# Convolutional attention block on one Trainium2 core: stage seams reordered, context quarters taken two at a time

## The chip, the cores and the metric

The kernel runs on one core of a Trainium2 chip. The core has five engines, each with its own strictly ordered instruction stream: TensorE (PE, matrix products), VectorE (DVE), ScalarE (ACT), GpSimd (POOL) and SyncE (SP, which issues transfers here). They meet only at semaphores that the program writes out by hand. The metric is the device time of one execution in microseconds (us).

## What is computed

The input holds 2 images of 512 channels and 4096 positions. Each is normalised by groups of 16 channels, passes one attention layer over its positions, and is added to the result:

```python
g_vec = mean(softmax(xf, axis=2) * xf, axis=2)        # one number per channel
kv_in = concatenate([broadcast(g_vec), xf], axis=1)   # 1024 channels
q = proj(proj(xf, q_w1), q_w2)                        # proj: 1x1 conv, affine, ReLU
k = proj(proj(kv_in, k_w1), k_w2)
v = proj(kv_in, v_w)                                  # q, k, v: 256 channels
attn = softmax(q.T @ k / sqrt(256), axis=-1)          # 4096 x 4096
x = x + proj(ctx(attn, v), o_w)                       # xf is the group-normalised x
```

All numbers are 32-bit. Products run in a reduced 32-bit form, so every operand is held as a high part and a low remainder, and a product is hi·hi + lo·hi + hi·lo.

## The kernel before

**Stages of an image.** (1) Statistics: VectorE's sums per channel, two small TensorE products that average over groups (`group_means` L994, `group_variances` L1001), then `coefficients`. (2) Queries: eight blocks of 512 positions; a block's `q1` is 24 matmuls of 512 columns (2 outputs by 4 channel groups by 3 products), `q2` 12. High parts of x and of the weights come from ScalarE and GpSimd (`x_high_block`, `x_high_rest`, `q1_weights_high`), low parts from VectorE (`x_low_block` L1073, `q_weights_low` L1088, `q1_low` L1095). Beside them ScalarE's exponentials and VectorE's sums (`global_exp`, `global_sum` L1157) make g_vec. (3) Keys and values: `k1` of block 0, then small products with g_vec (`glob_ready`, from which VectorE makes the biases k_bias and v_bias), then `values_k2` and `k1` for the blocks in turn. Their weights need `input_weights_low` (w_lo, L1164) and `keys_weights_low` (L1171). (4) Attention: 32 tiles of 128 queries.

**An attention tile.** TensorE's `next_scores` makes the scores of the *next* tile (48 matmuls, eight key blocks), which VectorE copies into the buffer probs with a running maximum (L1192) while ScalarE afterwards takes four exponentials (L682), a quarter of 1024 keys each. VectorE transposes the quarters within blocks of 32 (L1205), SP moves each by four transfers into pt_raw (L454), which finishes the transposition. ScalarE casts pt_raw to pt_hi (L690) and GpSimd subtracts it from pt_raw to give pt_lo (L315). Then TensorE's `context` (L909) adds, for each quarter c, eight high products (pt_hi by both parts of v, 512 columns, L918) and eight low ones (pt_lo by v's high part, 256 columns, L922) into one bank. pt_hi and pt_lo have three places for four quarters: quarter 3 takes the place of quarter 0 and waits for the low products of quarter 0 (`pv_done`). probs has five chunks: quarters are transposed one chunk down, so the score copies of the next tile wait for the transfers of this one.

**Four tiles form a block.** `step_project` runs a block's first tile and puts the output projection of the block before (24 matmuls, `project_out`) between its quarters. ScalarE's relu (L711) fills y_out or y_last, `add_residual` adds x (GpSimd, L270), SP stores. The residual x comes into x_res, which has two halves, so outputs 2 and 3 get theirs after outputs 0 and 1 are stored.

**Seams.** Between image 0 and image 1, `last_step` does the last tile of image 0 with the group statistics of image 1 in its gaps, then `q1` of image 1's first block, with `turn_context` and the projection around it. In both images the statistics of x, the weights' parts and the first blocks come ahead of any large product.

What sets the order is the order of each engine's code alone. On PE's last step of an image:

```python
pe.wait_ge(wq_split, (b + 2) * NC)
q1(b + 1, 0, x_hi, x_lo, range(0, 1))
turn_context(t, g * NC, TPB - 1)
q1(b + 1, 0, x_hi, x_lo, range(1, NO))
for co in range(NC):
    project_out(g, co)
```

## Time and profile before

| what | value |
|---|---|
| runs | 1965.58, 1966.88, 1970.52 us; median 1966.88 |
| the profiled execution | 1970.8 us, its span 1968.9 us |
| PE busy | 1894.3 us, 96% of the span |
| VectorE, GpSimd, ScalarE busy | 1180.2, 915.1, 896.6 us |
| where PE idles | 75 us: the start, and seams between stages |
| image 0, image 1 | about 0 to 994 us, 994 to 1969 us |
| first scores of image 0, of image 1 | 238.6 us, 1198.5 us |

The profile is one execution. Its page gives busy time per engine and the costliest lines; the trace behind it gives each instruction with its start, its length, the idle time ahead of it and what ended that. The granted clock (PEclk) is the share of TensorE's full speed that the chip granted.

### The profile page before, as it was taken

The numbers are of one execution on the slowest core, as the hardware profiler recorded it, in microseconds if no ns is written. First come the engines' busy times: TensorE is split into PE (matmuls) and PEld (weight loads), VectorE is DVE, ScalarE is ACT, GpSimd is POOL, SyncE is SP. The second block draws the span as 40 slices with busy tenths as digits, with TensorE's granted clock in tenths as the row PEclk, the third lists the DMA queues.
The fourth block names the chain that finished last, engine by engine and source line by source line (L and its number), as shares of the span: only waits on it lengthen the run. The fifth ranks groups of instructions, "written<-read, shape, count | busy, mean of one in ns | idle before, by whom it ended". The sixth has DMA issues, their size and how long they took to land.

```text
span 1968.9 us, 31014 instructions
## 1 busy us (share of the span) xinstructions
PE 1894.3 (96%) x9656; PEld 1607.6 (82%) x9656; DVE 1180.2 (60%) x2269; ACT 896.6 (46%) x1334; POOL 915.1 (46%) x528
## 2 busy tenths in 40 slices
PE   2989999999999999999979999999999999999998
PEld 1778888888888888888867888888888888888886
DVE  7976675565656565565669667555455555555552
ACT  1754344444344444444458444444434444444443
POOL 1535434444443444444465562454545344444344
PEclk9999999999999999999999999999999999999999
DMA  6122155555454545555762222554444444444443
GB/s 243 43 86 73 50 123 129 132 122 140 105 144 101 144 112 140 121 139 127 215 210 69 92 80 46 118 131 108 126 112 117 107 123 101 123 115 119 119 120 104
DMA packets 223147, 232.75 MB, mean 118 GB/s; under 512 B 21504, under 2 KB 189696, under 8 KB 223104
## 3 DMA queue, kind: packets, MB, share of 16 engines
q1 hardware_dynamic: 223104, 232.23, 44.8%
q8 instruction: 21, 0.34, 0.1%
q14 instruction: 22, 0.18, 0.0%
HBM read 72.76 MB, written 25.17 MB: 50 GB/s over the span
## 4 chain that ended last, share of the span: by engine, by line
PE 85%; DVE 7%; issue 3%; SPq 2%; DMA 2%; POOL 1%; ACT 1%; POOLq 0%; DVEq 0%; ACTq 0%
PE ps L849 51%; PE ps L918 22%; PE ps L922 11%; DVE e_img L1157 1%; SPq L454 1%; DVE x_lo L1073 1%; DVE x_lo_odd L1073 1%; DVE h_lo L1095 1%; DMA x_img<-in_x_dram 1%; PE ps L932 1%; DVE max_part L1328 1%; SPq L396 0%; POOL pt_lo L315 0%; DMA w_raw<-in_w_proj_dram 0%; DMA pt_raw<-probs 0%
## 5 line engine op out<-in xcount | busy, mean ns | idle before, releaser
L315 POOL TENSOR_TENSOR pt_lo<-pt_raw,pt_hi 128x1024 fp32r<-128x1024 f32 x256 | 619.6, 2436 | 781.4 <-ACT pt_hi L690 781.2
L1192 DVE TENSOR_SCALAR_CACHE_REDUCE probs<-ps 128x512 f32<-128x512 f32 x512 | 350.9, 690 | 510.9 <-PE ps L849 502.6
L918 PE MATMUL ps<-v_hl,pt_hi 128*128 128x512 f32 x2048 | 517.9, 395 | 2.0 <-ACT pt_hi L690 2.0
L918 PEld LDWEIGHTS ps<-v_hl,pt_hi 128*128 128x128 f32 x2048 | 368.6, 189 | 69.4 <-ACT pt_hi L690 2.4
L690 ACT CAST pt_hi<-pt_raw 128x1024 fp32r<-128x1024 f32 x256 | 267.3, 1044 | 326.9 <-DMA pt_raw<-probs 311.3
L849 PE MATMUL ps<-k_hi,q_hi 128*128 128x512 f32 x1024 | 399.5, 390 | 0.5 <-DVE probs L1192 0.5
L849 PE MATMUL ps<-k_lo,q_hi 128*128 128x512 f32 x1024 | 398.9, 390 | 0.0
L849 PE MATMUL ps<-k_hi,q_lo 128*128 128x512 f32 x1024 | 398.6, 389 | 0.0
L1205 DVE STREAM_TRANSPOSE probs<-probs 128x1024 f32<-128x1024 f32 x248 | 308.9, 1246 | 112.6 <-ACT probs L682 99.3
L682 ACT ACTIVATE probs<-probs,neg_max 128x1024 f32<-128x1024 f32 x256 | 292.3, 1144 | 41.7 <-DVE neg_max L1217 41.7
L922 PEld LDWEIGHTS ps<-v_hl,pt_lo 128*128 128x128 f32 x2048 | 279.0, 190 | 21.9 <-POOL pt_lo L315 2.1
L922 PE MATMUL ps<-v_hl,pt_lo 128*128 128x256 f32 x2048 | 285.9, 282 | 0.7 <-POOL pt_lo L315 0.7
L704 ACT CAST ct_hi<-ps 128x256 fp32r<-128x256 f32 x64 | 23.8, 372 | 443.5 <-PE ps L932 443.5
L849 PEld LDWEIGHTS ps<-k_hi,q_hi 128*128 128x128 f32 x1024 | 192.4, 188 | 40.6 <-DVE probs L1192 2.1
L849 PEld LDWEIGHTS ps<-k_hi,q_lo 128*128 128x128 f32 x1024 | 192.3, 188 | 40.4
L849 PEld LDWEIGHTS ps<-k_lo,q_hi 128*128 128x128 f32 x1024 | 192.4, 188 | 38.1
L299 POOL TENSOR_SCALAR x_blk<-x_blk,neg_mean,unit 128x256 f32<-128x256 f32 x112 | 78.5, 714 | 100.1 <-DMA x_blk<-in_x_dram 100.1
L270 POOL TENSOR_TENSOR y_out<-y_out,x_res 128x512 f32<-128x512 f32 x60 | 79.6, 1337 | 40.9 <-ACT y_out L711 40.7
L1243 DVE TENSOR_TENSOR q_lo<-q_raw,q_hi 128x256 fp32r<-128x256 f32 x64 | 71.7, 1123 | 7.1 <-ACT q_hi L676 7.1
L849 PE MATMUL ps<-w_hi,x_hi 128*128 128x256 f32 x256 | 72.7, 284 | 0.0
L849 PE MATMUL ps<-w_lo,x_hi 128*128 128x256 f32 x256 | 72.4, 283 | 0.0
L849 PE MATMUL ps<-w_hi,x_lo 128*128 128x256 f32 x256 | 72.4, 283 | 0.0
(145 smaller groups left out, 2176.3 us busy)
## 6 DMA issues: line engine op xcount, KB each, us to landing
pt_raw<-probs SPq DMA_DIRECT2D x1000, 128.0 KB, 2.7
x_res<-in_x_dram SPq DMA_DIRECT2D x96, 256.0 KB, 3.3
x_img<-in_x_dram SPq DMA_DIRECT2D x16, 1024.0 KB, 12.1
out_dram<-y_out SPq DMA_DIRECT2D x60, 256.0 KB, 2.7
x_blk<-in_x_dram SPq DMA_DIRECT2D x28, 512.0 KB, 3.8
q_scratch<-lin SPq DMA_DIRECT2D x32, 256.0 KB, 2.1
q_raw<-q_scratch SPq DMA_DIRECT2D x64, 128.0 KB, 2.5
pt_raw<-turned_first SPq DMA_DIRECT2D x24, 128.0 KB, 2.7
```

What stands on the lines that cost most here:

```text
L270: nc.gpsimd.tensor_tensor(row, row, x_res[:, co % 2], ALU.add)\
L299: last = nc.gpsimd.tensor_scalar(x_blk[:, c, cols], x_blk[:, c, cols], neg_mean[:, c:c + 1], unit[:], ALU.add, ALU.mult)
L315: nc.gpsimd.tensor_tensor(pt_lo[:, at].rearrange("p m (a j) -> p m a j", a=NQ), pt_raw[:, c].rearrange("p a m j -> p m a j"), pt_hi[:, at] ...
L682: nc.scalar.activation(probs[:, c + 1], probs[:, c + 1], ACT.Exp, bias=neg_max[:, parity:parity + 1], accum_out=row_sums[:, parity, c:c + ...
L690: nc.scalar.copy(pt_hi[:, place(c, last)].rearrange("p m (a j) -> p m a j", a=NQ), pt_raw[:, c].rearrange("p a m j -> p m a j")).then_inc( ...
L849: last = nc.tensor.matmul(out_ap, w, m, start=(k == 0), stop=(k == n - 1))
L918: nc.tensor.matmul(bank, pt_hi[:, at, k], v_hl[:, m], start=(m == 0), stop=False)
L922: last = nc.tensor.matmul(bank[:, 0:TC], pt_lo[:, at, k], v_hl[:, m, 0:TC], start=False, stop=(m == NT - 1))
L1073: last = nc.vector.scalar_tensor_tensor(out=lo[:, c], in0=x_img[:, c, key_cols(block)], scalar=neg_mean[:, c:c + 1], in1=hi[:, c].bitcast( ...
L1192: nc.vector.tensor_scalar(score_cols(j), ps[:, S_BANK + j % RING_S], SCALE, None, ALU.mult, ALU.max, accum_out=blk_max[:, j:j + 1]).then_i ...
L1205: nc.vector.transpose(probs[:, c].rearrange("p (r m j) -> p r m j", r=NQ, m=KT), probs[:, c + 1].rearrange("p (m r j) -> p r m j", r=NQ, m ...
L1243: nc.vector.tensor_tensor(q_lo[:, slot], q_raw[:, slot], q_hi[:, slot].bitcast(F32), ALU.subtract)\
```

## The change

**Start.** Blocks 0 and 7 of image 0 are loaded in four quarters by channel group, each with its own semaphore, and VectorE's sums wait per quarter. The constants come ahead of block 7, the value affine after the query weights. VectorE makes the weights' low parts ahead of x's. `q1` of the first block becomes `q1_first` (the 16 matmuls with high x, waiting per channel group) and `q1_first_low` (the 8 with low x).

**Seam to keys and values.** `k1` of block 0 waits per channel group for the weights' parts (`k1_first`), whose last group VectorE makes before its last sums; the keys' second weights are split after g_vec. The values of tile 0 come ahead of the products with g_vec, those of tiles 1 to 3 and `k2` right behind them.

**First attention tile of an image.** ScalarE casts quarter 3 ahead of the next tile's exponentials rather than after two of them.

**Attention loop.** In all tiles but an image's first and last, `context_pair` takes two quarters' high products, then their low ones. In `step_project` the projections stand between and after the pairs.

**Between the images.** `q1_first` and `q1_first_low` as at the start, with the context's turn between them. ScalarE casts the first query layer's weights ahead of the second's, and takes the first query relus ahead of the projection's. VectorE finishes the last context before x's low part.

**End.** The last image's residuals are added by VectorE, and x for outputs 2 and 3 is loaded early into a chunk of probs (`x_end`).

```diff
+QUARTERED = (0, NBLK - 1)
...
+        def x_end(co):
+            return probs[:, NCH, (co - 2) * BLK:(co - 1) * BLK]
...
+                pool.wait_ge(vaff_in, 16)
...
-                for co in range(NC):
-                    add_residual(b * NBLK + NBLK - 1, co, True)
+                    for co in range(NC):
+                        add_residual(b * NBLK + NBLK - 1, co, True)
...
+            def load_quarters(n):
+                for c in range(NC):
+                    sp.dma_start(x_img[:, c, key_cols(n)], x[0, c, :, key_cols(n)]).then_inc(quarter_in(n, c), 16)
...
+            def load_end(b, blk, co):
+                sp.dma_start(x_end(co), x[b, co, :, blk * BLK:(blk + 1) * BLK]).then_inc(x_end_in[co - 2], 16)
...
+                else:
+                    sp.wait_ge(turned, START + (b + 1) * (NT * NCH))
+                    load_end(b, blk, 2)
+                    load_end(b, blk, 3)
...
-            for n in range(NBLK):
+            load_quarters(0)
+            for n in range(1, NBLK - 1):
                 load_block(0, n)
             sp.dma_start(aff[:], affine).then_inc(const_in, 16)
-            sp.dma_start(vaff[:], v_affine).then_inc(const_in, 16)
             sp.dma_start(ident[:], ident_in).then_inc(const_in, 16)
             sp.dma_start(group_mean[:], group_in).then_inc(const_in, 16)
+            load_quarters(NBLK - 1)
             load_weights(slice(0, NWQ), wq_in)
+            sp.dma_start(vaff[:], v_affine).then_inc(vaff_in, 16)
             load_weights(slice(NWQ, NW), wkv_in)
...
+                if first:
+                    pt_high(t, 3)
                 exponential(t + 1, (i + 1) % 2, 0)
                 exponential(t + 1, (i + 1) % 2, 1)
-                pt_high(t, 3)
+                if not first:
+                    pt_high(t, 3)
...
                     deviation(b + 1)
-                    q2_weights_high(b + 1)
+                    act.wait_ge(wq_in, b * 16 + 32)
+                    act.wait_ge(pv_done, START + (b + 1) * (NT * NCH) - (NCH - SPLIT_CHUNKS))
                     q1_weights_high(b + 1)
                 ctx_part_out(t, 1)
+                if more_images:
+                    q2_weights_high(b + 1)
                 ct_high(t, g * NC, TPB - 1)
                 if more_images:
                     act.wait_ge(img_ready, b * NBLK + NBLK + 2)
                     act.wait_ge(pv_done, START + (b + 1) * (NT * NCH))
                     x_high_block(b + 1, 1, 1, x_hi_odd)
+                    finish_q1(b + 1, 0)
                 for co in range(NC):
                     project_out(g, co, True)
...
-                    finish_q1(b, n - 1)
+                    if n > 1:
+                        finish_q1(b, n - 1)
...
                 global_exp(b, NPAIR - 1, 2)
+                global_exp(b, NPAIR - 1, 3)
                 finish_q2(b, NBLK - 2)
-                global_exp(b, NPAIR - 1, 3)
                 pair_scales(b)
                 finish_q2(b, NBLK - 1)
...
+            finish_q1(0, 0)
...
+            def q1_first(b):
+
+                for oc in range(NO):
+                    pe.wait_ge(q1_out, START + results(b, 0, oc) + 1 - NO)
+                    cols = slice(oc * P, (oc + 1) * P)
+                    for c in range(NC):
+                        if oc == 0 and c == 0:
+                            pe.wait_ge(xh_ready, q_half(b, 0, 0) + 2)
+                        elif oc == 0:
+                            pe.wait_ge(xh_half, b * Q_STEPS * (NC - 1) + c)
+                        if oc == 0:
+                            pe.wait_ge(wq_split, b * NC + c + 1)
+                        nc.tensor.matmul(ps[:, oc], wq_hi[:, WQ1 + c, cols], x_hi[:, c], start=(c == 0), stop=False)
+                        nc.tensor.matmul(ps[:, oc], wq_lo[:, WQ1 + c, cols], x_hi[:, c], start=False, stop=False)
+
+            def q1_first_low(b):
+                pe.wait_ge(xl_ready, START + q_half(b, 0, 1) + 1)
+                for oc in range(NO):
+                    cols = slice(oc * P, (oc + 1) * P)
+                    for c in range(NC):
+                        last = nc.tensor.matmul(ps[:, oc], wq_hi[:, WQ1 + c, cols], x_lo[:, c], start=False,
+                                                stop=(c == NC - 1))
+                    last.then_inc(q1_ready, 1)
...
+            def k1_first(b):
+                pe.wait_ge(xl_ready, START + kv_half(b, 0, 1) + 1)
+                for oc in range(NO):
+                    pe.wait_ge(q1_out, START + results(b, NBLK - 1, oc) + 1)
+                    cols = slice(oc * P, (oc + 1) * P)
+                    for c in range(NC):
+                        pe.wait_ge(wkv_split, b * (NC + 1) + c + 1)
+                        nc.tensor.matmul(ps[:, oc], w_hi[:, WK1 + c, cols], x_hi[:, c], start=(c == 0), stop=False)
+                        nc.tensor.matmul(ps[:, oc], w_lo[:, WK1 + c, cols], x_hi[:, c], start=False, stop=False)
+                        last = nc.tensor.matmul(ps[:, oc], w_hi[:, WK1 + c, cols], x_lo[:, c], start=False,
+                                                stop=(c == NC - 1))
+                    last.then_inc(k1_ready, 1)
...
+            def context_pair(t, parity, pair):
+                if pair == 0:
+                    pe.wait_ge(ctx_ready, START + t + 1 - RING_CTX)
+                bank = ps[:, CTX_BANK + parity]
+                for c in pair * 2, pair * 2 + 1:
+                    pe.wait_ge(pt_hi_done, t * NCH + max(c, 1) + 1)
+                    for k in range(KT):
+                        m = c * KT + k
+                        nc.tensor.matmul(bank, pt_hi[:, place(c), k], v_hl[:, m], start=(m == 0), stop=False)
+                for c in pair * 2, pair * 2 + 1:
+                    pe.wait_ge(pt_split, START + t * NCH + max(c, 1) + 1)
+                    for k in range(KT):
+                        m = c * KT + k
+                        last = nc.tensor.matmul(bank[:, 0:TC], pt_lo[:, place(c), k], v_hl[:, m, 0:TC],
+                                                start=False, stop=(m == NT - 1))
+                    last.then_inc(pv_done, 1)
...
-                for c in range(NCH):
-                    context(g * TPB + i, i % 2, c, first=first)
+                if first:
+                    for c in range(NCH):
+                        context(g * TPB + i, i % 2, c, first=True)
+                else:
+                    for pair in range(NCH // 2):
+                        context_pair(g * TPB + i, i % 2, pair)
...
-                for c in range(NCH):
-                    context(g * TPB, 0, c)
-                    if c == 1:
-                        project_out(g - 1, 0)
-                        project_out(g - 1, 1)
+                context_pair(g * TPB, 0, 0)
+                project_out(g - 1, 0)
+                project_out(g - 1, 1)
+                context_pair(g * TPB, 0, 1)
                 project_out(g - 1, 2)
...
-                    pe.wait_ge(wq_split, (b + 2) * NC)
-                    q1(b + 1, 0, x_hi, x_lo, range(0, 1))
+                    q1_first(b + 1)
                 turn_context(t, g * NC, TPB - 1)
                 if more_images:
-                    q1(b + 1, 0, x_hi, x_lo, range(1, NO))
+                    q1_first_low(b + 1)
                 for co in range(NC):
...
-                pe.wait_ge(wkv_split, (b + 1) * (NC + 1))
-                k1(b, 0, True)
+                k1_first(b)
                 q2(b, NBLK - 1)
+                values(b * NBLK, 0)
...
+                pe.wait_ge(q2_out, START + results(b, NBLK, 0))
...
-                with pe.Fori(0, NBLK - 1) as blk:
+                for u in range(1, TPB):
+                    values(b * NBLK, u)
+                pe.wait_ge(glob_done, b + 1)
+                values_k2(b, 0, TPB)
+                k1(b, 1)
+                with pe.Fori(1, NBLK - 1) as blk:
                     values_k2(b, blk)
-                    k1(b, blk + 1, False)
+                    k1(b, blk + 1)
                 values_k2(b, NBLK - 1)
...
-            pe.wait_ge(wq_split, NC)
-            q1(0, 0, x_hi, x_lo)
+            q1_first(0)
+            q1_first_low(0)
...
                     q_weights_low(b + 1)
+                finish_context(t, 1)
+                if more_images:
                     x_low_block(b + 1, 0, 0, x_hi, x_lo)
-                finish_context(t, 1)
                 ct_low(t, TPB - 1)
                 if more_images:
                     dve.wait_ge(img_ready, b * NBLK + NBLK + 2)
                     x_low_block(b + 1, 1, 1, x_hi_odd, x_lo_odd)
+                else:
+                    for co in range(NC):
+                        add_residual((b + 1) * NBLK - 1, co)
+
+            def add_residual(g, co):
+                row = out_row(co, True)
+                dve.wait_ge(o_relu, START + g * NC + co + 1)
+                if co < 2:
+                    dve.wait_ge(x_res_in[co], g * (16 * NC // 2) + 16)
+                else:
+                    dve.wait_ge(x_end_in[co - 2], 16)
+                nc.vector.tensor_tensor(row, row, x_res[:, co] if co < 2 else x_end(co), ALU.add).then_inc(y_ready, 1)
...
+                    if n == NBLK - 1:
+                        input_weights_low(b, NC - 1)
                     global_sum(b, pair, c)
                     global_sum(b, pair, c + 1)
-                    if n >= NBLK - NC:
+                    if NBLK - NC <= n < NBLK - 1:
                         input_weights_low(b, n - NBLK + NC)
-                    if n == NBLK - 1:
-                        keys_weights_low(b)
-                        pair_exponents(b)
                 q1_low(b, NBLK - 1)
+                pair_exponents(b)
                 global_sum(b, NPAIR - 1, 2)
                 global_sum(b, NPAIR - 1, 3)
...
+                keys_weights_low(b)
                 dve.wait_ge(glob_ready, b + 1)
...
-                dve.wait_ge(img_in[n], 16)
+                if n not in QUARTERED:
+                    dve.wait_ge(img_in[n], 16)
                 for c in range(NC):
+                    if n in QUARTERED:
+                        dve.wait_ge(quarter_in(n, c), 16)
                     last = nc.vector.bn_stats(bn_part[:, c, n], x_img[:, c, key_cols(n)])
...
             coefficients(0)
+            q_weights_low(0)
             x_low_block(0, 0, 0, x_hi, x_lo)
-            q_weights_low(0)
             x_low_block(0, 1, 1, x_hi_odd, x_lo_odd)
```

TensorE in a tile of the attention loop: the turn of the tile before (ctx_row), then the context products. Before:

```order
L932 MATMUL ps<-ident,ctx_row 128x128 x2
L913 ISA
L918 MATMUL ps<-v_hl,pt_hi 128x512 x8
L919 REGISTER_ALU
L922 MATMUL ps<-v_hl,pt_lo 128x256 x8
L918 MATMUL ps<-v_hl,pt_hi 128x512 x8
L922 MATMUL ps<-v_hl,pt_lo 128x256 x8
L913 REGISTER_ALU
L918 MATMUL ps<-v_hl,pt_hi 128x512 x8
```

After:

```order
L1016 MATMUL ps<-ident,ctx_row 128x128 x2
L998 ISA
L1001 MATMUL ps<-v_hl,pt_hi 128x512 x16
L1003 REGISTER_ALU
L1006 MATMUL ps<-v_hl,pt_lo 128x256 x16
L998 REGISTER_ALU
L1001 MATMUL ps<-v_hl,pt_hi 128x512 x8
L998 REGISTER_ALU
L1001 MATMUL ps<-v_hl,pt_hi 128x512 x8
L1003 REGISTER_ALU
```

Sixteen high products stand ahead of sixteen low ones; the second pair waits for each quarter's parts by itself.

ScalarE from the first exponentials of an image into its first tile; q_hi are queries of the tile after next. Before:

```order
L682 ACTIVATE probs,row_sums<-probs,neg_max 128x1024 x4
L690 CAST pt_hi<-pt_raw 128x1024 x2
L676 CAST q_hi<-q_raw 128x256
L690 CAST pt_hi<-pt_raw 128x1024
L682 ACTIVATE probs,row_sums<-probs,neg_max 128x1024 x2
L690 CAST pt_hi<-pt_raw 128x1024
```

After:

```order
L707 ACTIVATE probs,row_sums<-probs,neg_max 128x1024 x4
L715 CAST pt_hi<-pt_raw 128x1024 x2
L701 CAST q_hi<-q_raw 128x256
L715 CAST pt_hi<-pt_raw 128x1024 x2
L707 ACTIVATE probs,row_sums<-probs,neg_max 128x1024 x4
L715 CAST pt_hi<-pt_raw 128x1024
```

The fourth cast moved ahead of the four exponentials that two and two stood around it.

VectorE at the end of the query stage, from the low part of the last block of x on; e_img are the sums for g_vec, w_lo the weights of keys and values. Before:

```order
L1095 TENSOR_TENSOR h_lo<-lin,h_hi 128x512 x2
L1073 SCALAR_TENSOR_TENSOR x_lo<-x_img,neg_mean,x_hi 128x512 x4
L1157 SCALAR_TENSOR_TENSOR e_img,ex_part<-e_img,x_img 128x1024 x2
L1164 SCALAR_TENSOR_TENSOR w_lo<-w_raw,rstd,w_hi 128x256 x2
L1171 TENSOR_TENSOR w_lo<-w_raw,w_hi 128x512
```

After:

```order
L1187 TENSOR_TENSOR h_lo<-lin,h_hi 128x512 x2
L1165 SCALAR_TENSOR_TENSOR x_lo<-x_img,neg_mean,x_hi 128x512 x4
L1256 SCALAR_TENSOR_TENSOR w_lo<-w_raw,rstd,w_hi 128x256 x2
L1249 SCALAR_TENSOR_TENSOR e_img,ex_part<-e_img,x_img 128x1024 x2
```

The weights' last group now stands ahead of the two sums, and the keys' second weights (w_raw, w_hi, 512 columns) are gone from this place.

## Rows read from the trace of the kernel before

**Rows 1.** The page's first part: busy us, share of the span, instructions.

```profile
PE 1894.3 (96%) x9656; PEld 1607.6 (82%) x9656; DVE 1180.2 (60%) x2269; ACT 896.6 (46%) x1334; POOL 915.1 (46%) x528
```

**Rows 2.** PE's waits: waiting line, awaited engine and line: us, times, longest.

```profile
PE ps L998 <- DVE small L1302: 29.2, 1, 29.2
PE ps L849 <- DVE wq_lo L1088: 8.6, 1, 8.6
PE ps L849 <- issue: 6.9, 1, 6.9
PE ps L849 <- DVE w_lo L1171: 5.5, 2, 3.3
...
PE ps L918 <- ACT pt_hi L690: 2.0, 2, 1.0
```

**Rows 3.** Chain of waits, a loop tile: start, us, engine, line, count.

```profile
1301.59 10.91 PE ps L849 x48
...
1312.72 1.84 PE ps L918 x8
...
1314.56 0.95 PE ps L922 x8
```

**Rows 4.** Timeline, start: start, us, engine line operation [idle <-releaser].

```profile
25.35 2.47 DVE L1423 BATCH_NORM_STATS2 bn_part<-x_img 128x6 f32<-128x512 f32 x4 [0.24 <-DMA x_img<-in_x_dram]
...
33.63 4.59 DVE L1073 SCALAR_TENSOR_TENSOR x_lo<-x_img,neg_mean,x_hi 128x512 fp32r<-128x512 f32 x4
...
50.49 1.65 DVE L1095 TENSOR_TENSOR h_lo<-lin,h_hi 128x512 fp32r<-128x512 f32 x2 [3.25 <-ACT h_hi L595]
```

**Rows 5.** Windows: us, busy (x) of PE, PEld, DVE, ACT, POOL; PEclk, DMA, GB/s.

```profile
52.00:112.00 60.00, 55.23 (x231) 42.22 (x230) 59.79 (x82) 47.31 (x79) 28.41 (x19) 1.00 0.14 53
117.00:122.00 5.00, 5.00 (x15) 3.98 (x16) 4.77 (x15) 1.98 (x4) 0.00 (x0) 0.66 0.75 224
1001.00:1006.00 5.00, 5.00 (x15) 3.95 (x15) 0.25 (x1) 0.00 (x0) 0.00 (x0) 0.58 0.17 61
1078.00:1083.00 5.00, 4.88 (x21) 4.05 (x22) 4.80 (x15) 3.01 (x7) 0.00 (x0) 1.00 0.55 154
```

**Rows 6.** Timeline, first key product of each image.

```profile
116.94 0.50 PE L849 MATMUL ps<-x_hi,w_hi 128*128 128x512 f32 x1 [3.28 <-DVE w_lo L1171]
...
1078.12 0.50 PE L849 MATMUL ps<-x_hi,w_hi 128*128 128x512 f32 x1 [2.18 <-DVE w_lo L1171]
```

**Rows 7.** Timeline, first attention tile of image 0.

```profile
264.86 0.61 SPq L454 DMA_DIRECT2D pt_raw<-probs  x1
...
266.87 1.15 ACT L682 ACTIVATE probs<-probs,neg_max 128x1024 f32<-128x1024 f32 x1 [1.49 <-DVE neg_max L1217]
...
277.67 0.69 DVE L1192 TENSOR_SCALAR_CACHE_REDUCE probs<-ps 128x512 f32<-128x512 f32 x1 [3.11 <-DMA pt_raw<-probs]
```

**Rows 8.** The page's DMA issues: count, KB each, us to landing.

```profile
pt_raw<-probs SPq DMA_DIRECT2D x1000, 128.0 KB, 2.7
```

**Rows 9.** Timeline, casts of a quarter in the loop tile of rows 3.

```profile
1315.75 1.03 ACT L690 CAST pt_hi<-pt_raw 128x1024 fp32r<-128x1024 f32 x1
...
1316.86 2.41 POOL L315 TENSOR_TENSOR pt_lo<-pt_raw,pt_hi 128x1024 fp32r<-128x1024 f32 x1 [6.48 <-ACT pt_hi L690]
```

**Rows 10.** Timeline, between the images.

```profile
985.22 0.15 DVE L1309 TENSOR_TENSOR small<-mean_var,mean_g 128x4 f32<-128x4 f32 x1
985.40 2.33 DVE L1310 TENSOR_TENSOR small<-small 128x4 f32<-128x4 f32 x1
...
1015.99 0.47 PE L849 MATMUL ps<-x_hi_odd,wq_hi 128*128 128x512 f32 x1 [1.63 <-ACT lin L607]
...
1025.34 0.49 PE L849 MATMUL ps<-x_hi,wq_hi 128*128 128x512 f32 x1 [0.93 <-DVE x_lo L1073]
```

**Rows 11.** Timeline, the end.

```profile
1961.54 0.78 ACT L711 ACTIVATE y_last<-ps,aff 128x512 f32<-128x512 f32 x1 [0.58 <-PE ps L849]
1963.71 2.60 POOL L270 TENSOR_TENSOR y_last<-y_last,x_res 128x512 f32<-128x512 f32 x2 [2.75 <-DMA x_res<-in_x_dram]
```

47 lines of the change are left out of this document (24 added, 23 removed).

## The prediction, made before the changed kernel had run

> **What bounds the kernel now.** First the engines' busy times: TensorE (PE) works 1894.3 of 1968.9 us, the others about half [rows 1]. So in the attention loop a change pays only where it shortens PE's own stream, and 74.6 us of PE idleness are all that the seams between stages hold. Then PE's waits [rows 2]: one of 29.2 us at the start (before the image's statistics exist), one of 8.6 on the query weights, one of 6.9 between the images ("issue" here is a wait that the view gives no releaser), two together 5.5 on w_lo. The chain of waits in the loop [rows 3] is nothing but PE: 48 score matmuls of 512 columns in 10.91 us (0.227 each), then by quarters eight high ones (1.84) and eight low ones (0.95). The seams are read one by one in the timeline, and the granted clock (PEclk, share of full speed) beside them.
>
> **The change part by part** (gains in us of the profiled execution).
>
> *Start.* VectorE ends the last block's sums at 25.35 + 2.47 = 27.82, and goes on with the image itself at 33.63 [rows 4]. Quarter loads let the sums of the last block run into its arrival; they last 2.47 and keep one quarter behind it (0.62), of which a slower tail of quarters takes some, and 256 KB of value affine no longer go ahead: I take 1. SP's six more issues hide behind the transfers already queued; uncovered they would cost the same 1 back. From 33.63 VectorE makes x_lo (4.59, beside GpSimd; four of 0.69, as the copy of [rows 7] over as many columns takes, would be 2.8), then wq_lo, for which PE waits. After the change wq_lo goes first and PE begins as its first group is there, some 5 us earlier. That isn't the gain: from 52 to 112 VectorE is busy 59.79 of 60 us [rows 5], so this stage ends when VectorE's row of work ends. What it can gain is the earlier start (1) and its one idle stretch, 3.25 before h_lo at 50.49 [rows 4], which PE's earlier results fill. Ceiling 4.3; if x_lo, now wholly beside GpSimd, is slowed once more by as much (4.59 against 2.8: 1.8 more), 2.5 is left. I take 3.0.
>
> *Keys and values, image 0.* PE idles 3.28 at 116.94 until VectorE has w_lo [rows 6], and after it the granted clock is 0.66 over 5 us [rows 5], which loses 5 x 0.34 = 1.7. Now VectorE makes the last group's w_lo ahead of two of its sums, and PE starts group by group: both go, 5.0. PE then idles elsewhere: values(0), 12 matmuls of 256 columns by 0.119 [rows 3] = 1.4, now fill the time until the global vector; but the chain from it to k1(1) (VectorE's biases, the second query half) is as long as before, so 1.6 of the gain is waited out there. (The products with the global vector also wait for the last query relus now, which end about when the vector does; that is in the 1.6.) Take 3.4, bounds 1.5 and 5.0. *Image 1:* idle 2.18 [rows 6], no fall of the clock behind it [rows 5]; less 1.4 waited later: 0.8 (0 to 2.2).
>
> *First attention tile of each image.* ScalarE casts quarter 3 before the next tile's exponentials rather than after two of them. Quarter 3's last transfer is issued at 264.86 and such a one lands 2.7 later [rows 7, 8]: at 267.6; the cast adds 1.0 (as in [rows 9]). The exponentials, which start at 266.87, thus start at 268.6, 1.7 late. PE's two idle stretches there (1.0 each over both images [rows 2]) shrink. But what comes after hangs on the exponentials: they feed the transposes, these SP's four transfers, and VectorE's score copies wait 3.11 at 277.67 for one of these to have left the buffer [rows 7]; PE's sixth key block follows the third copy after it. So PE arrives earlier at a point that is 1.7 later: loss 1.6 in image 0; in image 1 the same row shows 0.65: -2.2 in all, bounds 0 and -5 (the clock falls, below).
>
> *Pairs.* Per tile PE turns between high and low form four times before, twice after, in 60 of 64 tiles. Eight high matmuls right after low ones take 1.84, against 8 x 0.2273 = 1.818 in a plain row [rows 3]: 0.02 a turn, 2 x 60 x 0.02 = 2.5. Bounds 0 and 2.7, if nothing arrives late. What is cast in time? Quarter 3's cast takes the buffer of quarter 0, which is free when the low products of quarter 0 end: before, 2.8 after the scores' end (plus 0.2 for the turn and the like), now 3.7 + 0.95 + 0.2 = 4.9. ScalarE then needs 1.03: 5.9 to 6.1. PE wants it after two pairs and a quarter: 0.2 + 2 x 2.79 + 1.84 = 7.6. Margin 1.5. GpSimd's remainder takes 2.41 more [rows 9]: 8.5, wanted at 9.4 + 1: margin 1 to 1.9. VectorE and SP go on with the next tile's scores 1 to 1.6 later, and have slack of their own. So the pairs should cost no wait.
>
> *Middle seam.* PE idles 6.9 until 1000.96 [rows 2], then runs at a granted 0.58 for 5 us [rows 5] (mostly the lower of its two levels, 1.2 instead of 2.4 GHz), losing 2.1, and idles 1.63 for the first query relu and 0.93 for x_lo [rows 10]. In it ScalarE casts the second query layer's weights ahead of the first's, and PE waits for VectorE's x_lo too. Now 16 of the 24 matmuls need only the high inputs: 16 x 0.227 = 3.6 us of work move into the 6.9, which keep about 1 at each end; the clock should stay up. The relu moved ahead takes the 1.63. Gain: 3.6 + 1.6 + up to 2.1 - what stays = 5.0; bounds 2 and 5.7. GpSimd is what speaks against: VectorE's statistics there stretch beside its long subtractions (one step on 128x4 numbers takes 2.33, its like 0.15 [rows 10]), and the new order moves these statistics about 1.7 later, so PE could wait for means and variances in the middle of quarter products.
>
> The Trainium skill (SBUF — State Buffer, Who interferes with whom) says that a VectorE instruction with two SBUF inputs and a GpSimd instruction that reads SBUF exclude each other for a whole instruction. The 2.33 agrees with it: about one GpSimd subtraction (2.41). By that rule each statistics step that falls behind a subtraction costs up to 2.4, and the middle seam would gain 2 rather than 5.
>
> *End.* The last relu starts at 1961.54 and takes 0.78: 1962.32. GpSimd waits 2.75 for the residual's transfer, which was issued after a store, and adds twice until 1966.31; the last store follows [rows 11]. Now the two late residuals are loaded early, and VectorE adds in about 0.68 (its like over 512 columns, the copy of [rows 7]): last store issued near 1963.05 instead of 1966.3. Gain 3.25 (2.5 to 3.5).
>
> Sum: 3.0 + 3.4 + 0.8 - 2.2 + 2.5 + 5.0 + 3.25 = 15.8. The profiled execution took 1970.8 (span 1968.9) and should take 1955.0; the median of the runs, 1966.88, lies 3.9 lower, hence 1951.
>
> **Rivals.** (1) *Slower: quarter 3 in pairs comes late in every tile.* The place is PE's third high group; the price decides from a margin of 1.5: if the cast and its wait lengthen by more, each 0.27 in 60 tiles takes the whole 15.8. A cast that waits for one exponential (1.15 [rows 7]) ahead of it would put 0.5 to 0.8 into each tile: 30 - 16 = 14 slower, 1981. For it: ScalarE's program runs strictly in order, and quarter 3's cast stands behind two exponentials. Against it: the margin was reckoned with these in it; PE waited for pt_hi only twice in all [rows 2]. 5%.
>
> (2) *The clock falls in new idle places.* Behind 3.28 of idleness the granted clock was 0.66 for 5 us, behind 2.18 it stayed up [rows 5, 6]. The new first tiles have stalls of some 2.4 each, and the seam keeps one of about 1. Each fall costs 1.7 to 2.1 [rows 5]: two to three make 1955 to 1957. [...] 20%.
>
> (3) *The middle seam's gain is eaten by GpSimd beside VectorE:* one statistics step more that is stretched as from 0.15 to 2.33 puts 2.2 into PE's way, and a part of a second makes it 3: 5.0 becomes 2, 1954. For it: the steps and the subtractions share the stretch already. Against it: PE has quarter products to do meanwhile. 15%.
>
> (4) *The pairs give nothing* (the 0.02 is a property of each group and not of the turn): 1953.5. 15%. (5) *Start and keys do not reach the end of their stages:* both are bound by VectorE, which has no gaps to give; 3.0 + 3.4 become 2: 1955.5. 10%. All of (2) to (5) at once would leave 1.4 of the 15.8: 1965.
>
> **How the numbers follow.** Forecast as summed 35%: 1951, own range 1948 to 1954 (the sum's errors of 1 in three terms). (2) to (5) fill 1953 to 1961, (1) lies above. Below: all upper ends, 4.3 + 5 + 2.2 - 0 + 2.7 + 5.7 + 3.5 = 23.4, give 1943.5. Range 1944 to 1961. A measurement tells 0.3%, 5.9 us, from no change: faster than 1961.0 by the forecast and nearly all of (2) to (5), 0.87; within, where several of these meet or (1) is mild, 0.08; slower, most of (1), 0.05.
>
> **What would show it.** Right: in a loop tile of the changed kernel, two rows of 16 high and 16 low matmuls without a wait between, and a whole tile shorter by 0.04; no pt_hi wait of PE beyond the first tiles; PE's 6.9 split into two short idle stretches with PEclk at 1.00 behind; the last relu followed by a VectorE add and a store within 1 us; the first tile's score copies later by about 1.7. Wrong: pt_hi or pt_lo among PE's waits 60 times; a granted clock under 0.9 in a seam where it was 1.00; VectorE's first idle stretch after 50 us still there; statistics of the second image with PE waiting beside them.

## The result: 5.6 us won where 15.8 were forecast

| | before | after |
|---|---|---|
| median of 20 runs each, us | 1967.70 (1964.9 to 1970.5) | 1962.08 (1956.4 to 1964.6) |
| ratio after / before | | 0.9968, 95% interval 0.9962 to 0.9974 |
| profiled execution: span | 1968.9 | 1961.8 |

The change is faster, just past the 0.3% that can be told from nothing, and outside the forecast range of 1944 to 1961. The first lines of TensorE's waits in the changed kernel's profile (us in all, times, longest) answer to [rows 2]:

```profile
PE ps L1084 <- DVE small L1407: 31.1, 1, 31.1
PE ps L883 <- DVE probs L1284: 4.8, 2, 2.5
PE ps L912 <- DVE wq_lo L1180: 4.6, 2, 3.6
PE ps L883 <- DVE h_lo L1187: 4.6, 5, 1.4
PE ps L1089 <- DVE small L1416: 3.5, 2, 2.6
PE ps L883 <- DVE x_lo L1165: 3.2, 2, 2.6
```

The 6.9 between the images, the 5.5 on w_lo and 4 of the 8.6 on wq_lo are gone. But the statistics at the start come 1.9 later (31.1 against 29.2), and four waits stand where there was little: 2.5 and 2.3 on score copies, 2.6 on the variances of image 1 (0.6 in the profile before), 2.6 on x_lo (0.9). Behind them and at the end the windows show the granted clock (columns as in [rows 5]):

```profile
275.00:280.00 5.00, 4.56 (x13) 3.65 (x14) 3.82 (x11) 3.17 (x5) 4.41 (x2) 0.66 0.85 216
989.00:992.00 3.00, 3.00 (x9) 2.42 (x10) 1.52 (x8) 0.85 (x3) 2.01 (x3) 0.50 1.05 388
1019.00:1024.00 5.00, 4.64 (x13) 3.72 (x14) 5.00 (x8) 3.54 (x5) 5.00 (x3) 0.66 0.38 141
1233.00:1238.00 5.00, 4.21 (x11) 3.31 (x12) 3.81 (x10) 3.41 (x5) 4.07 (x2) 0.66 0.76 175
1950.00:1955.00 5.00, 4.66 (x13) 3.72 (x14) 0.97 (x2) 0.80 (x2) 0.00 (x0) 0.66 0.03 11
```

Five stretches at or near half of full speed (1.2 of 2.4 GHz) lose 1.5 to 1.7 each, where the trace before had two [rows 5].

Since TensorE runs through from stage to stage, the starts of its first score products (of an image, of its tile 3, of tile 31) cut the span into stretches that can be compared one by one. For this the kernel before was traced twice more and the changed one once more (below, r_before_b, r_before_c, r_after_b):

| stretch, us | before: first trace, b, c | after: first trace, b | gain of the means | forecast |
|---|---|---|---|---|
| start to image 0's first score | 238.6, 238.3, 237.2 | 234.1, 234.5 | 3.8 | 6.4 |
| its first tiles, to tile 3 | 57.6, 57.6, 57.7 | 59.9, 59.3 | -1.9 | -1.6 |
| tiles 3 to 31 | 662.66 each time | 661.55, 661.57 | 1.1 | 1.25 |
| to image 1's first score | **239.6**, 236.7, 235.1 | 237.3, 235.0 | 1.0 | 5.8 |
| its first tiles | 58.3, 58.0, 59.0 | 59.6, 60.0 | -1.4 | -0.6 |
| tiles 3 to 31 | 662.67, 662.67, 662.66 | 661.55, 661.55 | 1.1 | 1.25 |
| last tiles and end | 49.5, 49.5, 49.3 | 47.9, 47.8 | 1.5 | 3.25 |
| span | 1968.9, 1965.5, 1963.7 | 1961.8, 1959.7 | 5.2 | 15.8 |

Little of the 15.8 is missing in the loop (0.3). The rest is missing at the start (2.6), between the images (4.8), in the first tiles (1.1) and at the end (1.7). The chain in the changed loop shows the pairs, 3.65 + 1.91 where twice 1.84 + 0.95 stood [rows 3]:

```profile
1291.50 3.65 PE ps L1001 x16
1295.15 1.91 PE ps L1006 x16
1297.07 10.91 PE ps L883 x48
```

### The profile page after: what moved, and what is told of

Read it like the earlier page. It is cut to its first block, busy times and chain, and to the rows that moved or that the text cites. A ratio compares the mean times of both kernels' runs of the same rounds, so it can differ in the third digit from the quotient of the medians.

```text
span 1961.8 us, 31009 instructions
## 1 busy us (share of the span) xinstructions
PE 1895.4 (97%) x9656; PEld 1611.0 (82%) x9656; DVE 1185.9 (60%) x2273; ACT 900.1 (46%) x1334; POOL 909.1 (46%) x524
## 4 chain that ended last, share of the span: by engine, by line
PE 88%; DVE 5%; DMA 2%; SPq 2%; issue 1%; ACT 1%; POOL 1%; DVEq 0%; ACTq 0%
PE ps L883 52%; PE ps L1001 22%; PE ps L1006 12%; SPq L470 1%; DMA pt_raw<-probs 1%; DVE x_lo L1165 1%; DMA x_img<-in_x_dram 1%; DVE max_part L1433 1%; PE ps L1016 1%; PE ps L985 1%; DVE x_lo_odd L1165 1%; DVE e_img L1249 1%; DVE h_lo L1187 0%; POOL pt_lo L327 0%; PE ps L989 0%
## 5 line engine op out<-in xcount | busy, mean ns | idle before, releaser
L1001 PE MATMUL ps<-v_hl,pt_hi 128*128 128x512 f32 x1920 | 462.7, 393 | 0.0
L1001 PEld LDWEIGHTS ps<-v_hl,pt_hi 128*128 128x128 f32 x1920 | 353.1, 188 | 69.3
L1006 PEld LDWEIGHTS ps<-v_hl,pt_lo 128*128 128x128 f32 x1920 | 246.2, 191 | 9.4
L1006 PE MATMUL ps<-v_hl,pt_lo 128*128 128x256 f32 x1920 | 249.1, 283 | 0.0
```

The source lines that it names most:

```text
L1001: nc.tensor.matmul(bank, pt_hi[:, place(c), k], v_hl[:, m], start=(m == 0), stop=False)
L1006: last = nc.tensor.matmul(bank[:, 0:TC], pt_lo[:, place(c), k], v_hl[:, m, 0:TC], start=False, stop=(m == NT - 1))
```

## The experiments

Medians stand beside the kernel before on the same chip (1966.6 to 1968.0 in the four groups).

**Late cast again.** The first tile's quarter 3 is cast after two exponentials, as before.

```diff
-                if first:
-                    pt_high(t, 3)
                 exponential(t + 1, (i + 1) % 2, 0)
                 exponential(t + 1, (i + 1) % 2, 1)
-                if not first:
-                    pt_high(t, 3)
+                pt_high(t, 3)
```

> The changed kernel with one part undone: in the first attention tile of each image ScalarE casts quarter 3 after two exponentials again. Theory: the early cast holds up the exponentials, so score copies wait for transfers, TensorE stands still 2.5 and 2.3 us in the second tile and then runs at the lower clock for 1.7 us each. Then both stretches go, TensorE keeps 1.0 + 0.4 us of idleness before the cast as in the kernel before, and the first two tiles together win 2.3 + 1.3 = 3.5 us: about 1958.5. Rival: the second tile stalls because its context is the first that takes quarters in pairs; then the stall stays and the time stays within 1 us of 1962.

Measured 1956.48, ratio 0.9938 (0.992 to 0.9956), 5.6 below the changed kernel. No wait on score copies is left over 0.5; the first tiles take 57.8 and 57.3 instead of 59.9 and 59.6, a gain of 4.4 between the two traces. The mechanism is in the changed kernel's timeline, second tile of image 0:

```profile
274.69 0.69 DVE L1284 TENSOR_SCALAR_CACHE_REDUCE probs<-ps 128x512 f32<-128x512 f32 x1 [4.69 <-DMA pt_raw<-probs]
...
275.44 0.79 PE L883 MATMUL ps<-k_hi,q_hi 128*128 128x512 f32 x1 [2.47 <-DVE probs L1284]
```

VectorE's score copy waits 4.69 for a transfer out of the buffer (3.11 in [rows 7]), and TensorE, with four score banks full, for the copy.

**Early cast alone, on the kernel before.** The same lines the other way round.

> The kernel before with one part alone: the early cast of quarter 3 in each image's first tile. Theory: the stall of the second tile belongs to this cast, not to the pairs or the seams: TensorE's 1.0 and 0.4 us before the late cast go, 1.8 to 2.5 us of waiting for VectorE's score copies come one tile on, mostly with the lower clock behind; each image loses 1 to 2 us, 3 in all: 1970. Rival: without pairs the second tile has room; then no stall over 1 us, and the time 1964 to 1967.

Measured 1969.69, ratio 1.0013 (1.0003 to 1.0022): slower by about 2.6 (less than 0.3%, but the interval lies clear of 1). The stalls are 1.4 and 2.3, without the lower clock behind them this time; the first tiles take 59.3 and 58.7, in the three traces before 57.6 to 57.7 and 58.0 to 59.0. The part costs time in either surrounding, so the seams and the pairs aren't its cause.

**Block 0 in one transfer.**

```diff
-QUARTERED = (0, NBLK - 1)
+QUARTERED = (NBLK - 1,)
...
-            load_quarters(0)
-            for n in range(1, NBLK - 1):
+            for n in range(NBLK - 1):
```

> The changed kernel with block 0 of image 0 loaded by one transfer again, and only block 7 in quarters. Theory: the four small transfers at the start cost the loads 2.2 us (block 1 landed at 11.27 instead of 9.06), which passes through all later blocks. Then block 6 lands near 22.6 instead of 24.9, the sums end 2 to 3 us earlier (near 27), the first product of TensorE starts near 34 instead of 36.8, and since VectorE bounds the query stage all of it arrives at the end: 1959 to 1960. Rival: the order of constants ahead of block 7 or chance made the loads late; then the first product stays at 36 to 37 and the time at 1962. Second rival: the earlier start is swallowed in the query stage; first product near 34, keys' first product no earlier than 112.

Measured 1958.75, ratio 0.9952 (0.9935 to 0.9969). The sums of the image as VectorE meets the loads, changed kernel:

```profile
5.53 0.69 DVE L1532 BATCH_NORM_STATS2 bn_part<-x_img 128x6 f32<-128x512 f32 x1 [0.29 <-DMA x_img<-in_x_dram]
8.23 0.69 DVE L1532 BATCH_NORM_STATS2 bn_part<-x_img 128x6 f32<-128x512 f32 x1 [2.01 <-DMA x_img<-in_x_dram]
11.29 2.48 DVE L1532 BATCH_NORM_STATS2 bn_part<-x_img 128x6 f32<-128x512 f32 x4 [2.36 <-DMA x_img<-in_x_dram]
...
24.89 4.84 DVE L1532 BATCH_NORM_STATS2 bn_part<-x_img 128x6 f32<-128x512 f32 x8 [0.28 <-DMA x_img<-in_x_dram]
```

and with block 0 whole:

```profile
6.38 2.48 DVE L1531 BATCH_NORM_STATS2 bn_part<-x_img 128x6 f32<-128x512 f32 x4 [6.38 <-DMA x_img<-in_x_dram]
9.09 2.47 DVE L1531 BATCH_NORM_STATS2 bn_part<-x_img 128x6 f32<-128x512 f32 x4 [0.24 <-DMA x_img<-in_x_dram]
...
22.72 4.84 DVE L1531 BATCH_NORM_STATS2 bn_part<-x_img 128x6 f32<-128x512 f32 x8 [0.32 <-DMA x_img<-in_x_dram]
```

In quarters, block 1 is there at 11.29 instead of 9.09, and every later block by as much later. Even with block 0 whole, block 7's quarters bring little: they land while VectorE is still at block 6's sums (4.84 without a gap), so 27.6 stands against 27.8 before. TensorE's first product starts at 34.64 instead of 36.81 and the first key product 2.3 earlier (110.1); 1.2 of it reach image 0's first score; in this trace the clock fell once more in between.

**Pairs alone, on the kernel before** (`context_pair` and its two callers, as in the diff).

> The kernel before with the pairs of context quarters alone. Theory: a tile of the loop is 0.04 us shorter, 1.1 us an image; but in the last tile of image 0 quarter 0 comes late as in the changed kernel (TensorE waits 1.5 us for pt_hi) and the statistics of image 1 fall beside GpSimd's subtractions, so that TensorE waits near 2.6 us for them; the idle stretch between the images absorbs most of that. Total 1.0 to 2.5 us faster than before: 1965 to 1966.5. Rival: the last tile's waits come from the other edits of the seam; then they are as before (0.6 us once) and the time is 2.3 us faster. Third: pairs cost a wait in every tile; then the first scores of tile 31 are no earlier against tile 3 than before.

Measured 1965.08, ratio 0.9986 (0.9977 to 0.9996). Tiles 3 to 31 take 661.57 and 661.55: exactly the changed kernel's, 1.1 an image. No tile of the loop waits. The expected 1.5 us wait for pt_hi in the last tile isn't there (0.13). TensorE's wait for the variances is there (2.60), which then seemed to be the pairs' doing.

**Seams alone:** the changed kernel without pairs (the two callers as before).

> The changed kernel with the pairs of quarters undone, all seams as changed. Theory: the loop loses 1.1 us an image (2.2), but the last tile of image 0 goes as in the kernel before, with 0.6 us of waiting for the variances instead of 2.6 and no lower clock behind it; the seam's own chain (statistics, query weights, x_lo) is what the next image starts from, so of these 3.5 us about half arrive. Total 1961 to 1964. Rival: the pairs carry the middle seam (their last tile is 2.2 us earlier and its transfers with it); then block 2's product starts 2 us later than in the changed kernel and the time is 1964 to 1966. Second rival: the stalls of the second tile of each image come from the pairs; then they vanish here and the time is 1958.

Measured 1962.32, ratio 0.9968 (0.9955 to 0.9981). The loop gives back 2.2 (662.66 and 662.67), yet the total is that of the changed kernel: in this trace the first tiles take 58.4 and 58.7 instead of 59.9 and 59.6, with no lower clock behind their stalls, and the end, at full clock, 46.2 instead of 47.9. By the medians alone the 2.2 couldn't be told: the intervals of this run and of the changed kernel overlap by more. The variances are waited for 2.59 without pairs too, and the stalls of the second tiles are there (1.74 and 2.20). So neither belongs to the pairs; my account of the 2.6 after the run before fell here.

**The kernels once more**, unchanged, for more traces.

> The kernel before once more, for a second trace. Question: is what the prediction read in the one profile (1970.8, the longest of its executions) there each time? Theory: some of it is chance. The idle 6.9 us between the images and the lower clock behind it repeat, since the query weights' transfer sets them; the short step of VectorE between two GpSimd subtractions (0.16 instead of 2.25) does not, so that TensorE waits 2.6 us for the variances here as in four other kernels. Rival: the kernel before always slips that step in; then 0.6 us again. Time 1965 to 1971.

> The kernel before a third time, for the same question: 0.6 or 2.6 us of waiting for the variances, and on which idle stretches the granted clock falls. Theory: it falls behind the 3.3 and 6.9 us each time, never behind 1.0, sometimes behind 1.1 + 0.9 at the end. Rival: it falls at random places. Time 1965 to 1971.

> The changed kernel once more, for a second trace. Theory: the two stalls of 2.3 to 2.5 us in the second tiles, the 2.6 for the variances and the 2.6 ahead of block 2 are the program's and repeat within 0.2 us; the loads at the start and the lower clock behind 1.1 + 0.9 us at the end are chance, so that the time lies between 1956 and 1964. Rival: the stalls vary as well; then one of the four is gone or halved.

Times 1967.45, 1965.56 and 1961.61. In both traces of the kernel before TensorE waits 2.6 for the variances, and the wait of 6.9 **is not there at all**: the last context product ends at 998.26 and the first query product starts at 998.32 in the first of them. Half of that was expected, the 6.9 was expected to repeat. Its waits of TensorE begin:

```profile
PE ps L998 <- DVE small L1302: 29.0, 1, 29.0
PE ps L849 <- DVE wq_lo L1088: 8.6, 1, 8.6
PE ps L849 <- DVE w_lo L1171: 5.5, 2, 3.3
PE ps L849 <- DVE h_lo L1095: 3.8, 5, 1.1
PE ps L1003 <- DVE small L1311: 3.5, 2, 2.6
```

So what was that wait? In the profile that the prediction rests on, TensorE's last context product ended at 994.06. VectorE's low part of x for the first query block came after it:

```profile
996.77 4.08 DVE L1073 SCALAR_TENSOR_TENSOR x_lo<-x_img,neg_mean,x_hi 128x512 fp32r<-128x512 f32 x4
...
1000.96 0.77 PE L849 MATMUL ps<-x_hi,wq_hi 128*128 128x512 f32 x1 [6.90 <-issue]
```

and in r_before_b:

```profile
995.48 2.74 DVE L1073 SCALAR_TENSOR_TENSOR x_lo<-x_img,neg_mean,x_hi 128x512 fp32r<-128x512 f32 x4
...
998.32 0.47 PE L849 MATMUL ps<-x_hi,wq_hi 128*128 128x512 f32 x1
```

In both, as in r_before_c, pairs alone and early cast alone, the first query product starts 0.1 behind the end of x_lo (here 1000.85 and 998.22). Of the 6.9 between the two, 4.2 is TensorE arriving earlier (it had waited 0.6 for the variances and not 2.6, and its clock stayed up behind that), and 2.6 is x_lo ending later. So the wait was long mostly because TensorE came early to a point that VectorE sets.

The granted clock falls behind the 3.3 on w_lo in all three traces of the kernel before, behind the 2.6 in the two that have it, behind the 2.2 of image 1's keys in one, and in none at the idle 1.1 and 0.9 of the last tile.

Of the changed kernel, the stalls repeat (1.87, 2.31, 2.60 and 2.74), one of them 0.6 shorter. The granted clock falls five times again, four times at the same places; it stays up behind the 2.60 and falls among the key products of image 0 instead.

**Statistics with one operand from PSUM.**

```diff
-                stat(b, 3, nc.vector.tensor_tensor(small[:, 4], mean_var[:, :, 0], mean_g[:], ALU.subtract))
-                stat(b, 4, nc.vector.tensor_tensor(small[:, 4], small[:, 4], small[:, 4], ALU.mult))
-                nc.vector.tensor_tensor(small[:, 3], small[:, 4], mean_var[:, :, 1], ALU.add).then_inc(stat_var, 1)
+                mean_ps, work_ps = ps[:, S_BANK, 0:NC], ps[:, S_BANK + 1, 0:NC]
+                nc.vector.tensor_tensor(work_ps, mean_ps, mean_var[:, :, 0], ALU.subtract)
+                stat(b, 3, nc.vector.tensor_tensor(small[:, 4], mean_ps, mean_var[:, :, 0], ALU.subtract))
+                stat(b, 4, nc.vector.tensor_tensor(work_ps, work_ps, small[:, 4], ALU.mult))
+                nc.vector.tensor_tensor(small[:, 3], work_ps, mean_var[:, :, 1], ALU.add).then_inc(stat_var, 1)
```

> The changed kernel, but the two VectorE steps of the group variances that took 2.25 us each in the last tile of image 0 read at most one operand from SBUF, the other from PSUM (one 128x4 instruction more). Theory: they stood still because GpSimd was subtracting, and two operands from SBUF meet GpSimd's reads. Then they take about 0.16 us each, TensorE's wait of 2.60 us for the variances and the 1.5 us of lower clock behind it go, and the image's work after it starts 3.5 to 4 us earlier: 1958. Rival: short VectorE steps are slow there for another reason (semaphores, the chain's own latency); then they stay above 1 us and the time at 1962. Second rival: the last tile ends earlier, but the query weights' transfer or GpSimd's residuals set the seam anyway; then the last context product ends 4 us earlier and block 2's product starts no earlier than before.

Measured 1957.18, ratio 0.9949 (0.9933 to 0.9964). In the changed kernel the two steps end as a GpSimd subtraction does (the three end at 984.06, 986.42 and 988.72):

```profile
981.67 7.05 POOL L327 TENSOR_TENSOR pt_lo<-pt_raw,pt_hi 128x1024 fp32r<-128x1024 f32 x3
...
984.19 2.25 DVE L1415 TENSOR_TENSOR small<-small 128x4 f32<-128x4 f32 x1
...
986.47 2.27 DVE L1416 TENSOR_TENSOR small<-small,mean_var 128x4 f32<-128x4 f32 x1
...
988.79 0.38 PE L1089 MATMUL ps<-small,group_mean 128*128 128x4 f32 x1 [2.60 <-DVE small L1416]
```

With an operand from PSUM, beside the same subtractions:

```profile
980.66 7.08 POOL L327 TENSOR_TENSOR pt_lo<-pt_raw,pt_hi 128x1024 fp32r<-128x1024 f32 x3
...
983.24 0.17 DVE L1417 TENSOR_TENSOR ps<-ps,small 128x4 f32<-128x4 f32 x1
983.44 0.16 DVE L1418 TENSOR_TENSOR small<-ps,mean_var 128x4 f32<-128x4 f32 x1
```

TensorE's wait is gone, and from tile 31 to image 1's first score it takes 232.1 instead of 237.3 and 235.0. What the rows of this case show agrees with the Trainium skill (SBUF — State Buffer, Who interferes with whom): a VectorE instruction with two operands from SBUF and a GpSimd instruction that reads SBUF exclude each other, and the later one waits until the earlier one has ended. In the trace that the prediction rests on, GpSimd happened to pause 0.40 between two subtractions, and the second step (0.16) slipped through. In each of the eleven other traces with the old form, two steps are stretched: in nine these two (2.2 to 2.3); in early cast alone and middle undone the subtraction ahead of them, elsewhere 0.15, takes 2.43 and 2.42 and the first of them 2.27, while the last takes 0.16 and 0.71, and TensorE waits 2.8 and 3.3.

**x's high part ahead of the residuals** on GpSimd, between the images.

```diff
                     q_weights_low(b + 1)
+                    pool.wait_ge(img_ready, b * NBLK + NBLK + 3)
+                    x_high_rest(b + 1, 2, 2, x_hi)
                     for co in range(NC):
...
-                for n in range(2, NBLK + 1):
+                for n in range(3, NBLK + 1):
```

> The changed kernel, but between the images GpSimd makes the high part of x for query block 2 ahead of the four residual additions instead of behind them. Theory: the wait of 2.6 us for x_lo before block 2's product (and 1.6 us of lower clock behind it) comes from GpSimd's wait for the late residuals' transfer, 2.9 us, and its additions. Then this wait goes, VectorE makes x_lo of block 2 right behind h_lo (done near 1015.3 instead of 1019.2), and since VectorE bounds the rest of the stage 3.5 us arrive at the end: 1958.5. Rival: VectorE's row of work ahead swallows it; the wait moves to the next blocks and the time stays at 1961 to 1962.

Measured 1956.34, ratio 0.9938 (0.992 to 0.9957). The chain that it cuts, changed kernel:

```profile
1010.96 1.42 POOL L281 TENSOR_TENSOR y_last<-y_last,x_res 128x512 f32<-128x512 f32 x1 [2.93 <-DMA x_res<-in_x_dram]
...
1012.89 1.85 POOL L281 TENSOR_TENSOR y_last<-y_last,x_res 128x512 f32<-128x512 f32 x1 [0.51 <-DMA x_res<-in_x_dram]
1014.73 3.21 POOL L320 TENSOR_SCALAR x_hi<-x_img,neg_mean,unit 128x512 fp32r<-128x512 f32 x3
...
1018.04 1.18 DVE L1165 SCALAR_TENSOR_TENSOR x_lo<-x_img,neg_mean,x_hi 128x512 fp32r<-128x512 f32 x1 [0.58 <-POOL x_hi L320]
...
1019.36 0.67 PE L883 MATMUL ps<-x_hi,wq_hi 128*128 128x512 f32 x1 [2.64 <-DVE x_lo L1165]
```

From tile 31 to image 1's first score it takes 232.9 instead of 237.3 and 235.0, though 1.5 of waiting comes one block later.

**The edits between the images undone,** all else as changed: casts, relus, last context and query products in the order before.

```diff
-                    q1_first(b + 1)
+                    pe.wait_ge(wq_split, (b + 2) * NC)
+                    q1_part(b + 1, 0, x_hi, x_lo, range(0, 1))
                 turn_context(t, g * NC, TPB - 1)
...
-                finish_context(t, 1)
                 if more_images:
                     x_low_block(b + 1, 0, 0, x_hi, x_lo)
+                finish_context(t, 1)
```

> The changed kernel with its edits between the images undone (order of the weights' casts, relus, last context and the query products as before); the rest as changed. Theory, after two more traces of the kernel before: the idle 6.9 us that these edits were to fill stood in one execution only; in the others TensorE comes from the last context product straight to the first query product, and the seam already takes as long as in the changed kernel. From the last loop tile's first score product (tile 31) to image 1's first score the kernel before took 236.7 and 235.1 us, the changed one 237.3 and 235.0. So 236 +- 1.5 here, and a total within 1.5 us of the changed kernel's 1962. Rival, as forecast: the edits are worth 5; then 240 and 1967.

Measured 1962.73, ratio 0.9972 (0.9961 to 0.9983), as the changed kernel: 0.7 us lie between the medians, inside both intervals. The stretch takes 237.4, as in the changed kernel's first trace, 2.4 more than in its second. No gain of this large edit can be told.

**Four edits together** (late cast, block 0 whole, statistics from PSUM, x's high part first).

> The changed kernel with four edits together: late cast in the first tile, block 0 in one transfer, x's high part of query block 2 ahead of the residuals, statistics with one operand from PSUM. Theory: the four mend different places and add up: 3.5 + 2.5 + 3.5 + 3.9 = 13 us off the changed kernel's 1962, 1949, ratio to the kernel before 0.990. Rival: the two edits of the middle seam share one chain (whichever is mended first gives the other's place to VectorE's row of work), so that they give 4 together: 1953.

Measured 1951.35 (1947.0 to 1951.9), ratio 0.991 (0.9894 to 0.9925): the best of all, 10.7 below the changed kernel. The parts measured 5.6, 3.3, 4.9 and 5.7 one by one, 19.5, and do not add up. The traces show where most of the difference lies. Counted only in the stretch that each one edits, against the mean of the changed kernel's two traces, the late cast gives 4.3, block 0 whole 1.4, and the two in the middle 4.0 and 3.2, together 12.9; the four at once give 10.8 in the same places. The two in the middle share about 1 (6.0 together) and the first tiles give 0.9 less. The rest of what the single edits won lies, in their traces, in stretches that they don't touch, mostly where the clock happened to stay up: at the end for block 0 whole and x's high part first, in the first tiles for block 0 whole and the statistics.

## Why the prediction was wrong, step by step

- **Middle seam, 5.0: this step failed most.** It took as the kernel's habit what stood in one execution: an idle 6.9 into which 3.6 us of products move. In two more traces TensorE never waits there, and the stretch is 2.9 and 4.5 shorter. What the new order wins in the first query block doesn't arrive either. Counted from tile 31's first score product, block 1 of the queries begins at 52.9 and 50.8 (57.1, 52.7 and 52.5 in the three traces before), but block 2 at 63.9 and 61.8 (66.5, 62.0 and 62.0). There TensorE waits for x_lo, whose high part stands behind GpSimd's residuals; with x's high part ahead of them block 2 begins at 59.9. Undoing the edits changes the time by nothing that can be told.
- **The shift to the median, 3.9,** counted the same thing twice. The profiled execution's span is 3.4 and 5.2 longer than those of the other two traces, and 2.9 and 4.5 of that is this stretch, from which the seam was to win.
- **Rival (3), GpSimd beside VectorE,** was the case, and not only in the changed kernel: 2.25 a step, as its price of 2.2 said. What was wrong was to count it as something that the change might bring; the kernel before had it in both other traces. That the changed kernel's first trace is 2.3 shorter in this stretch than the profiled one, near the 2 that the prediction worked out, is luck: the second is 4.6 shorter, and against the mean of the three traces before the gain is 1.0.
- **Start, 3.0:** measured 0.9, by the first product of the last query block (102.7 and 102.2 instead of 103.8, 103.6 and 102.7). The query weights' order worked (TensorE begins with the first group, its wait is 3.6 instead of 8.6), and VectorE's idle 3.25 ahead of h_lo is gone. The term "I take 1" for the loads had the wrong sign: quarters of block 0 cost 1.2 to 2.2 (the sums end at 29.8 to 30.8 in the seven traces with them, at 28.7 with block 0 whole). I had costed SP's issues, not the transfers.
- **Keys and values, 3.4 and 0.8:** in image 0 the 3.28 and the lower clock behind it went, as said; from the last query block's first product to the first score it takes 131.4 us, in the second trace, where the clock fell, 132.3, instead of 134.5 to 134.8. In image 1, whose idle 2.18 went too, nothing arrived (its lower bound): the keys begin 2.3 earlier behind the last query block, but from there to the first score it takes 122.7 and 122.5 instead of 120.4, 121.8 and 120.4.
- **First tiles, -2.2:** right in mechanism and place. With the clock up it measured -1.9 (early cast alone), in the changed kernel -3.3, because the stalls were mostly followed by the lower clock (rival 2).
- **Pairs, 2.5:** measured 2.2. Rival (1) did not come: no tile waits.
- **End, 3.25:** the tail went as worked out. From the last relu to the end of the span it was 6.6 before and is 1961.8 - 1958.5 = 3.3:

```profile
1957.74 0.78 ACT L736 ACTIVATE y_last<-ps,aff 128x512 f32<-128x512 f32 x1 [0.58 <-PE ps L883]
1957.91 1.69 SPq L491 DMA_DIRECT2D out_dram<-y_last  x2
1958.55 0.69 DVE L1387 TENSOR_TENSOR y_last<-y_last,probs 128x512 f32<-128x512 f32 x1 [0.67 <-ACT y_last L736]
```

  But in both traces the last projection ran at the lower clock for 1.7, behind idle 1.1 and 0.9, which were there before too without that. In three of the seven other traces with this end (block 0 whole, x's high part first, seams alone) it kept its clock and the whole 3.25 arrived. In none of the five traces with the old end did it fall there. Why it falls in some is open.
- **Rival (2), the clock,** at 20%: five stretches against two or three before, some 4 us in all. They are part of what the points above measured (in the first trace two in the first tiles, two in the middle seam and one at the end) and aren't a further term.

## What to carry to other kernels

Trace a kernel more than once before taking a wait away, above all when the profiled execution lies far from the median: a wait that stands in one trace of three is no term of a sum. Ask also whether the waiting engine came early: then its wait ends where another engine's row ends, and filling it may win nothing. An engine's wait is worth its length only if what sets the next start comes earlier as well; find the engine whose row of work has no gap, and what that waits for. Small vector steps on a critical chain should not have two SBUF operands while GpSimd works; a PSUM operand took them from 2.25 to 0.17 us.

## What the runs showed of the chip that was not expected

Four 256 KB loads at the start brought the same megabyte 1.9 us later than one of 1 MB (8.21 against 6.35); in the seven traces with quarters it landed at 7.5 to 8.2, in the seven with one load at 6.1 to 6.4. And behind idle stretches of like length the granted clock did different things: behind 2.60 it fell to 0.50 in one trace of the changed kernel and stayed up in the other, behind 2.2 it stayed up in three traces of image 1's key products and fell in two. Most falls cost 1.5 to 1.7, the one between the images in [rows 5] 2.1, and one in seams alone 3.3 (0.50 over 6.60 us). What decides is open; a few falls more or less are of the size by which executions of one kernel differ (1964.9 to 1970.5 before).
